# The product of probabilities and v: from 32-bit to 16-bit halves for every second unit

**Trace summary.** How to read it: one execution, slowest core, us unless ns; L and a number is a source line. 1 busy time by engine, 2 the same in 40 slices (tenths; PEclk the granted TensorE clock), 3 DMA queues, 4 the chain that set the end, 5 groups by cost and what they waited for, 6 DMA issues and landing times.

```text
span 2903.8 us, 73433 instructions
## 1 busy us (share of the span) xinstructions
PE 2806.0 (97%) x26626; PEld 2147.2 (74%) x26626; DVE 2079.3 (72%) x5717; ACT 1706.2 (59%) x4291; POOL 1805.8 (62%) x2188
## 2 busy tenths in 40 slices
PE   6999999999999999579999999999999999999998
PEld 5888888888888888456767767677676767767676
DVE  6888888888888888646566665666657566675664
ACT  5878888888888888534444444444444444444443
POOL 3666666676676776655565565656656566565654
PEclk9999999999999999889999999999999999999999
DMA  2443334333333333275557666667656667666662
GB/s 73 116 116 92 92 92 91 88 94 93 89 91 89 92 92 91 63 146 122 117 123 112 129 118 118 125 111 129 119 119 128 117 121 114 129 120 116 124 112 31
DMA packets 506301, 308.80 MB, mean 106 GB/s; under 512 B 354508, under 2 KB 454580, under 8 KB 505908
## 3 DMA queue, kind: packets, MB, share of 16 engines
q1 hardware_dynamic: 436820, 221.48, 32.3%
q0 software_dynamic: 69120, 82.62, 19.7%
HBM read 164.67 MB, written 76.02 MB: 83 GB/s over the span
## 4 chain that ended last, share of the span: by engine, by line
PE 55%; issue 1%; DVE 1%; ACT 1%; DMA 1%; POOL 0%; SPq 0%; ACTq 0%; POOLq 0%; DVEq 0%
PE ps_s L743 9%; PE ps_s L744 9%; PE ps_s L745 9%; PE ps_t L745 6%; PE ps_t L743 6%; PE ps_t L744 6%; PE ps_v L745 3%; PE ps_v L743 3%; PE ps_v L744 3%; PE ps_c L745 1%; PE ps_c L744 1%; PE ps_c L743 1%; DVE sb_z L1265 0%; ACT sb_g L692 0%; PE ps_b L925 0%
## 5 line engine op out<-in xcount | busy, mean ns | idle before, releaser
L692 ACT ACTIVATE sb_g<-ps_s,sb_b1e 128x512 f32<-128x512 f32 (+1 forms) x768 | 458.3, 601 | 401.2 <-PE ps_s L745 396.1
L743 PE MATMUL ps_s<-sb_xT,sb_w_hi 128*128 128x512 f16 (+1 forms) x1536 | 520.1, 339 | 36.0 <-DMA sb_xT<-sb_xg 25.3
L543 POOL DMA_INDIRECT out_x<-sb_y,sb_toki x320 | 507.4, 1585 | 59.2 <-issue 59.2
L591 ACT ACTIVATE sb_xg<-ps_s,sb_mn 128x77 f32<-128x77 f32 x2048 | 467.2, 342 | 107.5 <-DVE sb_mn L1029 79.8
L744 PE MATMUL ps_s<-sb_xT,sb_w_hi 128*128 128x512 f16 (+1 forms) x1536 | 518.3, 337 | 0.0
L745 PE MATMUL ps_s<-sb_xT,sb_w_lo 128*128 128x512 f16 (+1 forms) x1536 | 518.1, 337 | 0.0
L542 POOL TENSOR_TENSOR sb_spare<-sb_spare 1x1 f32<-1x1 f32 x320 | 186.2, 582 | 519.6 <-ACT sb_y L702 519.6
L702 ACT ACTIVATE sb_y<-sb_z,sb_eww 128x256 f32<-128x256 f32 x320 | 162.7, 508 | 538.0 <-DVE sb_z L1265 538.0
L1245 DVE TENSOR_TENSOR sb_h_lo<-sb_g,sb_h_hi 128x512 f16<-128x512 f32 (+1 forms) x768 | 450.5, 587 | 26.4
L467 POOL TENSOR_TENSOR sb_xg<-sb_xg,sb_gp 128x616 f32<-128x616 f32 x256 | 355.1, 1387 | 159.6 <-ACT sb_xg L591 156.5
L744 PE MATMUL ps_t<-sb_w_lo,sb_h_hi 128*128 128x256 f16 x1536 | 418.7, 273 | 0.0
(11 more groups left out here) (174 smaller groups left out, 6706.7 us busy)
## 6 DMA issues: line engine op xcount, KB each, us to landing
sb_w1st<-in_w SPq DMA_DIRECT2D x32, 1024.0 KB, 5.3
sb_w2st<-in_w SPq DMA_DIRECT2D x32, 1024.0 KB, 5.8
sb_xin<-in_x SPq DMA_DIRECT2D x64, 256.0 KB
sb_res<-in_x SPq DMA_DIRECT2D x64, 256.0 KB, 3.3
out_x<-sb_x SPq DMA_DIRECT2D x64, 256.0 KB, 3.3
token_rows<-sb_rows SPq DMA_DIRECT2D x64, 256.0 KB, 2.8
sb_kblk<-sb_kc SPq DMA_DIRECT2D x512, 9.6 KB
sb_xg<-token_rows,sb_gidx POOLq DMA_INDIRECT x320, 3.1
```

Source lines behind the costliest of these rows:

```text
L543: pool.indirect_dma_start(out, bass.IndirectOffsetOnAxis(toki[0:n, e % NW_SLOTS, j:j + 1], 0), y[0:n, i, :], None, compute_op=ALU.add).the ...
L591: ins = act.activation(ex[:, j % 2, SK * h:SK * h + SK], ps_s[:, h // HB, SK * (h % HB):SK * (h % HB) + SK], ACT.Exp, bias=mn[:, j % 2, h: ...
L692: act.activation(g32[:, f % 2, 0:n], up_bank(f)[:, 0:n], ACT.Gelu, bias=b1e[:, par, f:f + 1], scale=1.0 / WS).then_inc(gelu_done, 1)
L743: pe.matmul(o, a_hi, b_hi, start=first, stop=False)
```

**Timings so far.**

- time, median of 3 (lowest to highest): 2907.4 us (2903.27 to 2908.15)
- the profiled execution: its time, its span: 2905.63 us, 2903.8 us
- busy over the span: PE, DVE, ACT, POOL: 97%, 72%, 59%, 62%
- busy from 200 to 1100 us (attention): PE, DVE, ACT, POOL: 99%, 87%, 83%, 70%
- granted TensorE clock, mean: 0.991

**Computes.**

```python
logits = q @ k.T / sqrt(16) + neg          # per head
attn = softmax(logits) * group_prob
out = attn @ v                             # the product that is changed
x = x + out @ wo + bo
...
valid = pos < C                            # C = 1229: the slot bound
```

**Change tried.** For odd units (the second eight heads) the probabilities and v are each split into a high and a low float16 half. ScalarE's copy out of `ps_t` writes the high half; a new VectorE instruction `probs_lo` (128x640) writes the low half, `ps_t` minus the high one. GpSimd splits v once per batch (two instructions over 128x240). TensorE then issues three float16 matmuls per block in place of one float32 matmul. `ps_t` is free for the next transposes only after `probs_lo`. Even units stay as they are, with one buffer instead of two for `pT`. Apart from that, the slot bound `over` is made with a constant tile of 1e6 in place of an immediate.

```diff
@@ GpSimd, end of one_step
+                if b.exists():
+                    pool.wait_ge(v32_done, b.n + 1)
+                    if after(UNITS * (b.n - 1)):
+                        pool.wait_ge(pv_done, UNITS * (b.n - 1))
+                    pool.tensor_copy(v_hi[:, b.par, :, :], v32[:, b.par, :, 1, :]).then_inc(v_hi_done, 1)
+                    pool.wait_ge(v_hi_done, b.n + 1)
+                    pool.tensor_tensor(v_lo[:, b.par, :, :], v32[:, b.par, :, 1, :], v_hi[:, b.par, :, :], ALU.subtract).then_inc(v_lo_done, 1)
@@ ScalarE, probs_copy
-                act.activation(pT[:, j % 2, :], ps_t[:, 0:UP], ACT.Copy).then_inc(pt_copied, 1)
+                act.activation(pT_hi[:, :] if j % 2 else pT[:, :], ps_t[:, 0:UP], ACT.Copy).then_inc(pt_copied, 1)
@@ TensorE, probs_T
                 if after(u):
                     pe.wait_ge(pt_copied, u)
+                    if j % 2 == 0:
+                        pe.wait_ge(pt_lo_done, u // 2)
@@ TensorE, probs_v
+                if j % 2:
+                    pe.wait_ge(pt_lo_done, (u + 1) // 2)
+                    pe.wait_ge(v_lo_done, bb.n + 1)
...
-                    ins = pe.matmul(o, pT[:, j % 2, P * n:P * n + P], v32[:, bb.par, n, c, :], start=(n == 0), stop=(n == NJ - 1),
-                                    skip_group_check=True)
+                    rows_n = slice(P * n, P * n + P)
+                    if j % 2:
+                        ins = three(o, pT_hi[:, rows_n], pT_lo[:, rows_n], v_hi[:, bb.par, n, :], v_lo[:, bb.par, n, :],
+                                    n == 0, n == NJ - 1, True)
+                    else:
+                        ins = pe.matmul(o, pT[:, rows_n], v32[:, bb.par, n, c, :], start=(n == 0), stop=(n == NJ - 1),
+                                        skip_group_check=True)
@@ VectorE
+            def probs_lo(b, j):
...
+                dve.wait_ge(pt_copied, u + 1)
+                if after(u - 1):
+                    dve.wait_ge(pv_done, u - 1)
+                dve.tensor_tensor(pT_lo[:, :], ps_t[:, 0:UP], pT_hi[:, :], ALU.subtract).then_inc(pt_lo_done, 1)
@@ VectorE, one_step: after the gate's logits, ahead of least(b, 1)
+                probs_lo(b, -1)
                 if b.exists():
                     least(b, 1)
@@ VectorE, one_step: ahead of q_lo
                 if b.exists():
                     least(b, 3)
+                probs_lo(b, 1)
                 if a.exists():
                     dve.wait_ge(q_hi_done, a.n + 1)
@@ VectorE, slot bound
-                    dve.tensor_scalar(over[:, :], pos[:, :], float(CAP), 1e6, ALU.is_ge, ALU.mult)
+                    dve.scalar_tensor_tensor(over[:, :], pos[:, :], float(CAP), beyond[:, :], ALU.is_ge, ALU.mult)
```

More of the change, by code:

```diff
@@ L184, in moe_kernel @@
         v32 = sb("v32", [P, 2, NJ, DC, VW])
+        v_hi = sb("v_hi", [P, 2, NJ, VW], F16)
+        v_lo = sb("v_lo", [P, 2, NJ, VW], F16)
         mn = sb("mn", [P, 2, HC])
@@ L190, in moe_kernel @@
         rden = sb("rden", [P, 4, HC])
-        pT = sb("pT", [P, 2, UP])
+        pT = sb("pT", [P, UP])
+        pT_hi = sb("pT_hi", [P, UP], F16)
+        pT_lo = sb("pT_lo", [P, UP], F16)
         att = sb("att", [P, 2, TT, D])
@@ L211, in moe_kernel @@
         over = sb("over", [P, TT * K])
+        beyond = sb("beyond", [P, TT * K])
         slotf = sb("slotf", [P, TT * K])
@@ L268, in moe_kernel @@
         q_done, q_hi_done, q_lo_done = sem("q_done"), sem("q_hi_done"), sem("q_lo_done")
-        v_done, v32_done = sem("v_done"), sem("v32_done")
+        v_done, v32_done, v_hi_done, v_lo_done = sem("v_done"), sem("v32_done"), sem("v_hi_done"), sem("v_lo_done")
         s_done, min_done, exp_done = sem("s_done"), sem("min_done"), sem("exp_done")
         sum_done, rden_done, mult_done = sem("sum_done"), sem("rden_done"), sem("mult_done")
-        pt_done, pt_copied = sem("pt_done"), sem("pt_copied")
+        pt_done, pt_copied, pt_lo_done = sem("pt_done"), sem("pt_copied"), sem("pt_lo_done")
         pv_done, norm_done = sem("pv_done"), sem("norm_done")
@@ L447, in _ @@
             pool.memset(neg_half[:, :], -0.5)
+            pool.memset(beyond[:, :], 1e6)
             pool.memset(spare[:, :], 0.0)
@@ L740, in _, with three @@
         def _(pe):
[L741 to L745, removed]
+            def three(o, a_hi, a_lo, b_hi, b_lo, first, last, skip=False):
+                pe.matmul(o, a_hi, b_hi, start=first, stop=False, skip_group_check=skip)
+                pe.matmul(o, a_hi, b_lo, start=False, stop=False, skip_group_check=skip)
+                return pe.matmul(o, a_lo, b_hi, start=False, stop=last, skip_group_check=skip)
             pe.wait_ge(b_loaded, NBIAS)
@@ L993, in _ @@
             dve.memset(picks[:, 0, TT * K, :], 0.0).then_inc(seen_done, 1)
+            dve.wait_ge(zeroed, 4)
             dve.wait_ge(cst_loaded, 16)
@@ L1048, in inverses @@
                 dve.reciprocal(rden[:, j % 4, :], den[:, j % 2, :]).then_inc(rden_done, 1)
+            def probs_lo(b, j):
+                if not unit_batch(b, j).exists():
+                    return
+                u = unit(b, j)
+                dve.wait_ge(pt_copied, u + 1)
+                if after(u - 1):
+                    dve.wait_ge(pv_done, u - 1)
+                dve.tensor_tensor(pT_lo[:, :], ps_t[:, 0:UP], pT_hi[:, :], ALU.subtract).then_inc(pt_lo_done, 1)
             def normalise(b, j):
@@ L1092, in one_step @@
                         dve.wait_ge(pv_done, UNITS * (b.n - 1))
+                    if after(b.n - 1):
+                        dve.wait_ge(v_lo_done, b.n - 1)
                     dve.scalar_tensor_tensor(v32[:, b.par, :, :, :].rearrange("p j c w -> p (j c w)"), ps_a[:, 0:NJ * DC * VW], 1.0 / WS,
```

**After the run.** Slower: a run takes 1.1% more time than it did.

The changed kernel takes 2937.78 us (median of 4 runs, 2934.88 to 2940.79), the kernel before on the same chip 2906.1 us. The ratio is 1.0111, with a 95% interval of 1.0095 to 1.0127: slower by 1.1%, some 32 us. The profiled execution took 2937.09 us, with a span of 2935.3 us.

What follows compares the result with a forecast made beforehand. VectorE, at no less than about 17.7 us per batch, was taken to bound the gain at 0.6 us per batch, 36 us. After losses, 0.2 us per batch, some 14 us, gave 2893 us, range 2860 to 2933 us.

Steps and rivals of the forecast that it cites:

- TensorE's gain: Attention phase, odd units: fifteen float16 matmuls replace ten float32 records, saving 0.7 us per odd unit, 1.4 us per batch.
- the price of the passes: Attention phase: each odd unit adds one VectorE pass over 128x640, about 0.8 us, so 1.6 us per batch.
- VectorE becomes the bound: Attention phase: the passes bring VectorE from 15.9 to about 17.5 us per batch, so TensorE does not stay the bound.
- one tiny instruction for another: Slot bound on VectorE: the new form merely swaps one tiny instruction for another; no cost was given.
- GpSimd's two new instructions fit its idle time: Attention phase: the two instructions added to GpSimd fit within its 30% of idle time.
- the gain that remains: Attention phase: after losses where TensorE idles for q_lo, 0.2 us per batch is gained, some 14 us.
- a floor of 17.7 us: VectorE in the attention phase: with handovers, no less than about 17.7 us per batch, bounding the gain at 36 us.
- The loss that was named: The second pass stands ahead of q_lo, so TensorE idles before transposing the attention's result, losing part of the gain.
- The other side: Passes ahead of a least or q_lo add half of 1.6 us to the scores loop; 2933 us; slower given 0.35.
- The slow case of the forecast: Attention loop of scores, least and exponentials lengthens while old waits stay: 0.4 us per batch, 2933 us; slower given 0.35.

**Why the prediction was wrong.**

The forecast was 2893 us, a small gain, with a range up to 2933 us; 2937.78 us was measured, a loss of 1.1%.

**The main cause** of the loss is a wait of VectorE for GpSimd that the kernel before just missed. The new VectorE pass over the probabilities delays the small slot instructions into GpSimd's multiply by the group probabilities. In each of 48 batches of the changed kernel one of them, over two or four elements, then lasts until the multiply ends: the slot bound took 1189 ns on average, against 163 ns for the same instruction put alone into the kernel before. With the two small tiles that three of the slot instructions use laid in PSUM, and nothing else changed, the three that use them no longer wait (the slot bound took 169 ns; the cast beside them still waited in 6 of 49 batches), and the ratio to the kernel before falls from 1.0111 to 1.0013. Moving the instructions out of the multiply's way gave 1.0025.

**Right: TensorE's gain.** It was put at 0.7 us per odd unit. Fifteen float16 matmuls took 0.53 us in place of 1.21 us.

**Right: the price of the passes, and that VectorE becomes the bound.** The pass was put at 0.8 us and took 815 ns. VectorE's busy share of the attention phase rose from 87% to 97%, and is still 95% with the wait taken away, when TensorE's is 93%.

**The step that failed: VectorE's instructions were added up as if each kept its length wherever it falls.** The forecast put VectorE at 17.5 us per batch; it was busy 18.2 us. It said that the slot bound is one tiny instruction for another, and that GpSimd's two new instructions fit its idle time. It compared each engine's work with its own idle time, and did not ask what GpSimd is doing when VectorE's delayed stream gets there. The wait of about 1.0 us per batch (1189 less 146 ns) makes 0.46 us per batch: 18.74 us with it, 18.28 us with the slot instructions moved, where the instruction that writes v starts at 28.42 us in the first batch and at 1180.14 us in the last. The rest of the wait does not lengthen the batch: VectorE idles 0.57 us per batch with it and 0.90 us without. GpSimd's new subtraction also touches VectorE: the split of the normalised rows went from 680 to 826 ns on average, some 0.15 us per batch. It took 0.67 to 0.68 us in the 7 batches where that subtraction was over when it began, or 0.03 us later, and 0.83 to 0.87 us in the 41 where it ran on for 0.28 us or more; what this costs was not tested by itself.

**Mis-sized: the gain that remains.** The forecast had 0.2 us per batch left over, from a floor of 17.7 us: 17.5 us of work on VectorE and some 0.2 us of handovers. With the slot instructions moved there was none: 18.28 us, against 18.27 us before. VectorE's busy time was sized well, 17.4 us (some 0.3 us of it still owed to GpSimd: the split of the rows takes 833 ns for 680, a cast 293 for 157). Its idle time was not: 0.9 us per batch, in waits that the passes did not fill.

**The loss that was named does not cost.** The forecast said that TensorE would idle ahead of the transposes of the attention's result, since they wait for `q_lo`. It did, for 0.83 us per batch; but with the second pass put behind `q_lo` that wait shrank to 2.4 us in 49 batches, other waits of TensorE grew by 22 us, and the time stayed (2909.4 against 2910.0 us). The passes cost by their length: cut to a tenth of the columns, with most of that work left out, the kernel took 2876 us.

**The other side.** The slow case of the forecast, 2933 us, was near in size by luck: its mechanism (passes ahead of the least or of `q_lo` lengthening the loop of scores and exponentials, while the old waits stay) is not what the runs show. The old wait did not stay: VectorE's idle time before the least of the scores fell from 76 to 6.5 us of 900.

Left open: why VectorE keeps 5% of idle time with the slot instructions moved (of 44 us in 900, 18 are spent behind the scores and 11 behind ScalarE's high half of the transposed rows), and what holds the kernel with the narrow passes at 2876 us.

**What to carry to other kernels.**

Before work is added to a nearly full engine, look in the trace for what the other engines run at the moments to which its later instructions will move: here a margin of 0.16 us between VectorE and GpSimd was worth 1% of the kernel. A tiny instruction with a long mean may be a wait in disguise, as 1189 ns for four elements was here; compare its end with the ends on other engines, and take the wait away by its operands (here a tile in PSUM) or by its place. A gain on the engine that sets the pace is bounded by the slack of the next one: 1.4 us per batch off TensorE's products came to nothing when 1.6 us was added to VectorE.

**What the runs showed of the hardware.**

VectorE waited for GpSimd's multiply (two inputs in SBUF, 1.38 us) in three forms: with two inputs from SBUF, with one input and an immediate (both 1189 ns on average), and as a cast of two elements from SBUF to SBUF (1.31 us). The length of the wait follows the multiply, not the instruction that waits: 48 of 48 ended 0.01 to 0.04 us after it. It did not wait in others: reading at most one input from SBUF and the other from PSUM, `over`, `slotf` and `idx` took 0.17, 0.15 and 0.16 us during the multiply, and the sum over 128x616 in SBUF took 0.80 us before the change, although the multiply began 0.04 us after it (at 208.54 against 208.50 us). GpSimd lost nothing: its multiply took 1388 ns on average before and 1387 ns after.

The Trainium skill, page "SBUF — State Buffer", section "Who interferes with whom", says that VectorE and GpSimd share a pair of SBUF ports, held for a whole instruction, and that a VectorE instruction with two SBUF inputs (against a GpSimd instruction that reads SBUF), or a copy, cast or `tensor_scalar` in a two-port mode, blocks against GpSimd, while a `tensor_reduce` does not. The times agree in each case: 1189 ns for the two forms of `over`, 1.31 us for the cast, 0.80 us for the reduction. No run here shows which port or mode was used.
